# Diagonal of the depthwise-convolution weights written by DMAs from the third batch on, with the weights stored column-outermost

**Profile.** One profiled execution on the slowest core, in us unless ns is written; L12 is line 12 of the kernel. 1 busy time (PEld: TensorE's weight loads), 2 busy tenths in 40 slices (PEclk: granted clock), 3 DMA queues, 4 the chain that ended last, 5 costly groups with the idle time before them and its releaser, 6 DMA issues. The chain is left out here.

```text
span 1501.7 us, 24297 instructions; the slowest of 8 cores (1488.7 to 1501.7 us)
## 1 busy us (share of the span) xinstructions
PE 1395.1 (93%) x8208; PEld 1332.6 (89%) x8208; DVE 1149.6 (77%) x2089; ACT 970.7 (65%) x1449; POOL 630.0 (42%) x614
## 2 busy tenths in 40 slices
PE   6997999499999999999999999999886989699988
PEld 5997999379999999999999999998776989699988
DVE  7984665588888888888888888888956996355455
ACT  5553554048888888888888888887423563355432
POOL 6640232125555555555555555556704661000000
PEclk9998999569999999999999999999997999799977
DMA  4532785540050410502205013000085441210001
GB/s 129 124 83 64 216 260 203 126 95 5 5 99 7 82 24 3 102 7 56 49 5 102 5 29 77 6 7 6 11 250 158 119 127 33 56 32 17 16 32 48
DMA packets 109115, 107.97 MB, mean 72 GB/s; under 512 B 49584, under 2 KB 99776, under 8 KB 106688
## 3 DMA queue, kind: packets, MB, share of 16 engines
q1 hardware_dynamic: 108800, 105.09, 27.7%
q10 hardware_dynamic: 192, 1.33, 0.5%
HBM read 69.16 MB, written 37.16 MB: 71 GB/s over the span
## 5 line engine op out<-in xcount | busy, mean ns | idle before, releaser
L939 POOL TENSOR_TENSOR a_e_lo<-a_e_full,a_e_hi 128x384 fp32r<-128x384 f32 x432 | 451.9, 1046 | 364.7 <-ACT a_e_hi L949 348.3
L1026 DVE TENSOR_REDUCE a_mx_part<-a_ps_m 128x2 f32<-128x768 f32 x408 | 390.6, 957 | 99.6 <-PE a_ps_m L1126 93.1
L975 ACT ACTIVATE a_e_full<-a_ps_s 128x768 f32<-128x768 f32 x432 | 350.2, 811 | 103.1 <-PE a_ps_s L1144 88.7
L949 ACT ACTIVATE a_e_hi<-a_e_full 128x768 fp32r<-128x768 f32 x399 | 334.0, 837 | 0.0
L1144 PE MATMUL a_ps_s<-a_q,a_k_hi 97*128 97x384 f32 x864 | 294.1, 340 | 0.8 <-DVE a_mx_part L1026 0.8
L1144 PE MATMUL a_ps_s<-a_q,a_k_lo 97*128 97x384 f32 x864 | 293.3, 339 | 0.0
L1012 DVE TENSOR_TENSOR a_e_lo<-a_e_full,a_e_hi 128x384 fp32r<-128x384 f32 x432 | 252.0, 584 | 2.8 <-ACT a_e_hi L949 2.8
L1126 PE MATMUL a_ps_m<-a_k_hi,a_q 96*128 96x384 f32 x816 | 217.9, 349 | 19.7 <-DMA a_q<-q_lo 19.7
L1158 PE MATMUL a_ps_o<-a_e_hi,a_v 128*97 128x384 f32 x864 | 227.0, 344 | 6.7 <-DVE a_e_lo L1012 3.8
L1158 PE MATMUL a_ps_o<-a_e_lo,a_v 128*97 128x384 f32 x864 | 220.9, 337 | 0.0
L369 PE MATMUL c_acc<-c_x_split,c_band 128*128 128x288 f32 x864 | 158.0, 333 | 37.5 <-issue 13.8
(11 more groups left out here) (148 smaller groups left out, 1799.5 us busy)
## 6 DMA issues: line engine op xcount, KB each, us to landing
c_tap_raw<-in_taps SPq DMA_DIRECT2D x24, 288.0 KB, 6.3
local<-c_res SPq DMA_DIRECT2D x24, 288.0 KB, 3.5
v<-n_v SPq DMA_DIRECT2D x6, 1152.0 KB, 8.0
a_v<-v SPq DMA_DIRECT2D x8, 864.0 KB, 12.8
a_k_hi<-k_hi SPq DMA_DIRECT2D x15, 432.0 KB, 7.6
a_k_lo<-k_lo SPq DMA_DIRECT2D x15, 432.0 KB, 13.8
c_x_raw<-in_x SPq DMA_DIRECT2D x12, 288.0 KB, 6.8
n_xc<-in_x SPq DMA_DIRECT2D x6, 576.0 KB, 7.0
```

The costliest lines, as they stand in the source:

```text
L939: pool.tensor_tensor(e_lo[:, e, 1], e_full[:, e, 1], f32(e_hi[:, e, 1]), ALU.subtract).then_inc(lo_pool, 1)
L949: act.activation(e_hi[:, slot(par, n)], e_full[:, slot(par, n)], ACT.Copy).then_inc(e_hi_made, 1)
L975: act.activation(e_full[:, slot(par, n)], ps_s[:, n % 2, :, 0:CHUNK], ACT.Exp, scale=float(HD) ** -0.5).then_inc(e_made, 1)
L1026: dve.tensor_reduce(mx_part[:, par, t, 2 * pair:2 * pair + 2], max_bank(h, u), AX.X, ALU.max).then_inc(mx_red[u % 2], 1)
```

**Old kernel.**

- time, median of 3 (lowest to highest): 1500.26 us (1496.91 to 1501.71)
- the profiled execution, slowest core: 1501.7 us span
- TensorE matmul, weight load busy, whole span: 93%, 89%
- VectorE, ScalarE, GpSimd busy, whole span: 77%, 65%, 42%
- VectorE busy in 1220 to 1240 us (second convolution): 18.85 of 20 us
- VectorE busy in 1240 to 1260 us (its last batches): 16.71 of 20 us
- DMA share and rate in 1220 to 1240 us: 0.46, 131 GB/s
- one issue of a load on SyncE at the stage's start: 0.33 to 0.51 us

**Reference program.**

```python
# layer 0
local = lax.conv_general_dilated(x, conv_w, (1, 1), 'SAME', dimension_numbers=('NCHW', 'OIHW', 'NCHW'), feature_group_count=C)
local = local * inv[None, :, None, None] + (bn_beta - bn_mean * inv)[None, :, None, None]
...  # q, k, v from layernorm(x); q += layernorm(local); softmax attention; projection; x + out
# layer 1
y = lax.conv_general_dilated(x, dw_w, (1, 1), [(3, 3), (3, 3)], dimension_numbers=('NCHW', 'OIHW', 'NCHW'), feature_group_count=C)
y = y + dw_b[None, :, None, None]
...  # layernorm, 384 -> 1536, gelu, response norm, 1536 -> 384, residual
```

**Modification.** The taps are laid out by the host as [partition, batch, column, matrix], and `band` becomes [partition, buffer, column, part, matrix]. The 128 columns of one stationary matrix, which lay next to one another, are now 288 bytes apart (2 parts x 36 matrices x 4 bytes), while all of a channel's block, for both parts and all 36 matrices, is one run of 4,608 bytes on each of its 16 partitions. Batches 0 and 1 still fill both buffers by VectorE and ScalarE, zeros included. From batch 2 on eight DMAs of SyncE's queue, one for each channel, copy the split taps (72 KB each, 576 KB in all) from `tap` onto the diagonal. The order of loads and stores is changed with it, splitting runs two batches ahead in place of one, and the finishing of results trails by one batch in place of two.

```diff
-        tap_raw = sb("tap_raw", [P, RAW, BG, TAPS])
-        tap_hi = sb("tap_hi", [P, TB, BG, TAPS], F32R)
-        tap_lo = sb("tap_lo", [P, TB, BG, TAPS])
-        band = sb("band", [P, 2, 2, BG * OE, PC, PS], F32R)
+        tap_raw = sb("tap_raw", [P, RAW, PS, BG * OE])
+        tap = sb("tap", [P, TB, PS, 2, BG * OE], F32R)
+        band = sb("band", [P, 2, PC * PS, 2, BG * OE], F32R)
...
-            return band[:, n % 2, part, :, c, :]
+            return band[:, n % 2, c * PS:(c + 1) * PS, part]
...
+        def stationary(n, part, at):
+
+            return band[:, n % 2, :, part, at]
+
         def widened(eng, n):
 
-            at_least(eng, wide_act, (n + 1) * len(ON_ACT[0]))
-            at_least(eng, wide_dve, (n + 1) * len(ON_DVE[0]))
+            if n >= BY_ENGINE:
+                eng.wait_ge(band_in[n % 2], n // 2 * PC * 16)
+            elif n >= 0:
+                eng.wait_ge(wide_act, sum(len(on) for on in ON_ACT[:n + 1]))
+                eng.wait_ge(wide_dve, sum(len(on) for on in ON_DVE[:n + 1]))
...
+            def place(n):
+
+                sp.wait_ge(tap_lo_made, n + 1)
+                sp.wait_ge(conv_done, (n - 1) * BG)
+                for c in range(PC):
+                    rows = slice(c * PS, (c + 1) * PS)
+                    sp.dma_start(f32(band[rows, n % 2, rows]), f32(tap[rows, n % TB])).then_inc(band_in[n % 2], 16)
...
-            for n in range(1, BATCHES + 5):
-                if n < BATCHES:
-                    load(n)
-                if n == BATCHES and first is not None:
+            for n in range(1, RAW + 1):
+                load(n)
+            for n in range(BATCHES + 2):
+                if BY_ENGINE <= n + 1 < BATCHES:
+                    place(n + 1)
+                if n + RAW + 1 < BATCHES:
+                    load(n + RAW + 1)
+                if n == BATCHES - RAW and first is not None:
...
-                if n >= 5:
-                    store(n - 5)
+                if n >= 2:
+                    store(n - 2)
...
-            for n in range(BATCHES):
-                at = 0
-                for j, upto in enumerate(DVE_AFTER):
-                    for part, c in ON_DVE[n][at:upto]:
-                        widen(n, part, c)
-                    at = upto
-                    if n >= 2:
-                        finish((n - 2) * BG + j)
-                if n == 1:
-                    channel_affine()
-            for g in range(PG - 2 * BG, PG):
+            for n in range(BY_ENGINE):
+                for part, c in ON_DVE[n]:
+                    widen(n, part, c)
+            channel_affine()
+            for g in range(PG):
                 finish(g)
...
-                    pe.matmul(acc[:, g % BANKS, 0:2 * RUN], band[:, n % 2, 0, j * OE + oe].rearrange("p c s -> p (c s)"),
+                    pe.matmul(acc[:, g % BANKS, 0:2 * RUN], stationary(n, 0, j * OE + oe),
                               x_split[:, n % XB, j, :, o:o + RB, e:e + WB], start=oe == 0, stop=False)
...
-                    last = pe.matmul(acc[:, g % BANKS, 0:RUN], band[:, n % 2, 1, j * OE + oe].rearrange("p c s -> p (c s)"),
+                    last = pe.matmul(acc[:, g % BANKS, 0:RUN], stationary(n, 1, j * OE + oe),
                                      x_split[:, n % XB, j, 0, o:o + RB, e:e + WB], start=False, stop=oe == OE - 1)
...
-        return out.reshape(PG, P, TAPS).transpose(1, 0, 2)
+        return out.reshape(PG // BG, BG, P, BLOCKS * BLOCKS, PS).transpose(2, 0, 4, 1, 3).reshape(P, PG // BG, PS, -1)
```

More of the change, by code:

```diff
@@ L35 @@
 BLOCKS = 3
+BG = 4
 TAPS = BLOCKS * BLOCKS * PS
@@ L116, in conv_stage @@
 def conv_stage(nc, tag, src, taps, affine, dst, beside, of_channel, first=None):
-    BG = 4
     BATCHES = PG // BG
@@ L124, in conv_stage @@
     OE = BLOCKS * BLOCKS
+    BY_ENGINE = 2
     UNITS = [(part, c) for part in range(2) for c in range(PC)]
-    ON_ACT = [[(0, PC - 2), (0, PC - 1), (1, PC - 2), (1, PC - 1)]] + [UNITS[PC:PC + 4]] * (BATCHES - 1)
+    ON_ACT = [[(0, PC - 2), (0, PC - 1), (1, PC - 2), (1, PC - 1)], UNITS[PC:PC + 4]]
     ON_DVE = [[u for u in UNITS if u not in on_act] for on_act in ON_ACT]
-    ACT_AFTER, DVE_AFTER = (2, 3, 4, 4), (4, 8, 10, 12)
+    assert len(ON_ACT) == BY_ENGINE
     FIRST_BESIDE = 2
-    assert len(beside.cuts) + FIRST_BESIDE < BATCHES and BG == len(ACT_AFTER)
+    assert len(beside.cuts) + FIRST_BESIDE < BATCHES
     with ExitStack() as ctx:
@@ L155, in conv_stage @@
         tap_in = [sem(f"tap_in{k}") for k in range(RAW)]
+        band_in = [sem(f"band_in{k}") for k in range(2)]
         stored = [sem(f"stored{k}") for k in range(2)]
@@ L163, in conv_stage @@
         dst_v = dst.rearrange("o (n g c) (s r) -> (o n) (c s) g r", g=BG, c=PC, s=PS)
-        taps_v = taps.rearrange("p (n g) t -> n p g t", g=BG)
+        taps_v = taps.rearrange("p n s o -> n p s o")
         batch_norm = affine.shape[1] == 4
@@ L176, in wide, with widened_high_0 @@
         def wide(n, part, c):
-            return band[:, n % 2, part, :, c, :]
+            return band[:, n % 2, c * PS:(c + 1) * PS, part]
         def narrow(n, part):
-            return (tap_lo if part else f32(tap_hi))[:, n % TB].rearrange("p g (o s) -> p (g o) s", s=PS)
+            return f32(tap[:, n % TB, :, part])
+        def stationary(n, part, at):
+            return band[:, n % 2, :, part, at]
         def widened(eng, n):
-            at_least(eng, wide_act, (n + 1) * len(ON_ACT[0]))
-            at_least(eng, wide_dve, (n + 1) * len(ON_DVE[0]))
-        def widened_high(eng, n):
+            if n >= BY_ENGINE:
[3 more added lines that the diff above has]
+                eng.wait_ge(wide_dve, sum(len(on) for on in ON_DVE[:n + 1]))
+        def widened_high_0(eng):
             for done, units in ((wide_act, ON_ACT), (wide_dve, ON_DVE)):
-                at_least(eng, done, n * len(units[0]) + sum(part == 0 for part, c in units[n]))
+                eng.wait_ge(done, sum(part == 0 for part, c in units[0]))
         block = ctx.enter_context(nc.Block())
@@ L212, in _ @@
             sp.dma_start(par[:], affine).then_inc(par_in, 16)
-            for n in range(1, BATCHES + 5):
-                if n < BATCHES:
-                    load(n)
-                if n == BATCHES and first is not None:
+            for n in range(1, RAW + 1):
[6 more added lines that the diff above has]
+                if n == BATCHES - RAW and first is not None:
                     into, source, arrived = first
                     sp.dma_start(into, source).then_inc(arrived, 16)
-                if n >= 5:
-                    store(n - 5)
-                if 0 <= n - FIRST_BESIDE - 1 < len(beside.cuts):
-                    beside.load(sp, n - FIRST_BESIDE - 1)
+                if n >= 2:
+                    store(n - 2)
+                if 0 <= n - FIRST_BESIDE + 1 < len(beside.cuts):
+                    beside.load(sp, n - FIRST_BESIDE + 1)
             for k in range(2):
@@ L232, in taps_high @@
                 widened(act, n - TB)
-                act.activation(tap_hi[:, n % TB], tap_raw[:, n % RAW], ACT.Copy).then_inc(tap_hi_made, 1)
+                act.activation(tap[:, n % TB, :, 0], tap_raw[:, n % RAW], ACT.Copy).then_inc(tap_hi_made, 1)
             def x_high(n):
@@ L241, in widen @@
             def widen(n, part, c):
-                at_least(act, conv_done, (n - 1) * BG)
                 act.wait_ge(tap_lo_made if part else tap_hi_made, n + 1)
@@ L257, in _ @@
             x_high(0)
-            for n in range(BATCHES):
-                if n == 0:
-                    for part, c in ON_ACT[0][:2]:
-                        widen(n, part, c)
-                if n + 1 < BATCHES:
-                    taps_high(n + 1)
-                    x_high(n + 1)
+            for part, c in ON_ACT[0][:2]:
+                widen(0, part, c)
+            taps_high(1)
+            x_high(1)
+            for part, c in ON_ACT[0][2:] + ON_ACT[1]:
+                widen(int((part, c) in ON_ACT[1]), part, c)
+            if batch_norm:
+                act.wait_ge(par_in, 16)
+                act.wait_ge(eps_made, 1)
+                act.activation(tmp[:, 0], par[:, 3], ACT.Sqrt, bias=eps_bn[:, 0:1]).then_inc(bn_sd, 1)
+            for n in range(BATCHES):
+                if n + 2 < BATCHES:
+                    taps_high(n + 2)
+                    x_high(n + 2)
+                if n == 1:
+                    act.wait_ge(bn_dve, steps_bn)
                 if 0 <= n - FIRST_BESIDE < len(beside.cuts):
                     beside.round(act, n - FIRST_BESIDE)
[L267 to L270, removed]
-                    at = upto
-                    if n >= 2:
-                        finish((n - 2) * BG + j)
[L274 to L278, removed]
-                if n == 1:
-                    act.wait_ge(bn_dve, steps_bn)
-            for g in range(PG - 2 * BG, PG):
+                if n >= 1:
+                    for j in range(BG):
+                        finish((n - 1) * BG + j)
```

(15 more changed lines are left out.)

**Predicted.** The prediction took TensorE to bound the convolution stages, with VectorE close behind. From 1500.3 us it took off 13 us regained there, giving 1487 us; it forecast 1488 us, 8 times in 10 between 1479 and 1585 us.

**Outcome.** Run time went up by 10.7%.

| | before | after |
|---|---|---|
| median of four runs | 1500.99 us | 1660.86 us |
| the profiled execution, slowest core | 1501.7 us | 1657.7 us |
| mean granted TensorE clock, cores | 0.945 to 0.958 | 0.897 to 0.904 |

The changed kernel is slower: the ratio to the kernel before is 1.1074, 95% interval 1.1054 to 1.1094. One of the four runs of each kernel (1545.76 and 1703.37 us) was slower, with a lower granted clock on one die; it is in the median and not in the ratio.

The account below looks back on a forecast made before the run.

Parts of the forecast that it names:

- TensorE sets the time in the convolutions: Convolution stages: TensorE bounds the time at 2.38 us a group, with VectorE close behind, busy 18.85 of 20 us.
- the sum: Whole kernel: 1500.3 us less 13 us regained in the convolution stages gives 1487 us; nothing outside the stages moves.
- TensorE sits idle at the boundary of a batch because its weights are late: Convolution stages: TensorE idles 1.39 us at a batch boundary, because the next batch's weights are late.
- Of the 27 us that the stages take above 48 x 2.38 = 114.2 us each, half is regained, 13 us: Both convolution stages: dropping the widening of ten of twelve batches each regains 13 of some 27 us above pure cadence.
- Eight issues take 3.5 us and a landing 3 to 4 us more, within the 9.5 us in which the other buffer is in use: Each batch's 576 KB of copies: issues about 3.5 us, landing perhaps 3 to 4 us more, fitting within 9.5 us.
- the strongest way to the slower side: Convolution weight loads 288 bytes apart: 107 ns grows to 180 ns, 83 us more, about 1570 us; slower had chance 0.42.
- The unfavourable case: Convolution weight loads with spread columns: 180 ns each, a group 3.24 us, kernel about 1570 us; slower had chance 0.42.

**Why the prediction was wrong.**

The main cause of the outcome: the change stores the 128 columns of each stationary matrix 288 bytes apart, and TensorE's weight load, which takes 107 ns or less side by side, then takes 242 ns. With that read alone put into the kernel before, and no copies, the time went from 1502.88 to 1674.62 us; with the read put side by side in the changed kernel, and all copies kept, it was 1491.03 us. (In both, batch 0 also waits for all of its weights, 6 to 7 us more a stage, and the matrices read are not the block-diagonal ones.)

- "TensorE sets the time in the convolutions": right before and after. What the sum left out is that the weight load can set TensorE's pace. The low matmuls moved half the columns of the high ones, and were 107 ns apart and the high ones 158; once the load took 242 ns, both kinds were 242 ns apart, over 1728 matmuls.
- "TensorE sits idle at the boundary of a batch because its weights are late": supported. The row of that idle time names no releaser, but VectorE's last write of weights ahead of it ends at 1213.58 + 0.93 = 1214.51 us, 0.10 us before the matmul at 1214.61 us (the kernel before):

```profile
1213.58 0.93 DVE L293 TENSOR_SCALAR c_band<-c_tap_lo,of_channel 128x576 fp32r<-128x576 f32 x2
```

With the copies and the reads side by side no idle time is left inside a stage. The copies came in together with a new order of loads, splitting and stores, and no run parts the two.

- "Of the 27 us that the stages take above 48 x 2.38 = 114.2 us each, half is regained, 13 us": too small. The run that shows it has the copies and the reads side by side: there the stages of one core were 24.0 us shorter. The 27 us (28.7 by the two stretches, 12.2 and 16.5 us) were 13.8 us of idle time of TensorE, and some of the rest was its slower pace where the granted clock was lower. In the changed kernel the stages are 210.2 and 211.3 us long, against 48 x 4.35 = 208.8 us at its own cadence, so 1.4 and 2.5 us are left and 24.8 us are gone as well. But there the copies cannot be thanked: with the slow loads and no copies the stages took 421.9 us together, against 421.5 us with them. That the kernel with copies and reads side by side as a whole gained 11.9 us by the medians (14 us, 10 to 18, by the ratio of 0.9906), close to the forecast 13 us, is luck: its batch 0 waited some 12 us longer in the two stages.
- "Eight issues take 3.5 us and a landing 3 to 4 us more, within the 9.5 us in which the other buffer is in use": the outcome was right, with two terms missed in opposite ways. The eight issues of a batch took 4.8 to 6.4 us, and a copy landed 2.4 or 2.5 us (median) after its issue: some 7 to 9 us in place of 6.5 to 7.5. In the changed kernel a batch lasts 4 x 4.35 = 17.4 us, which leaves more room; with the reads side by side it lasts 9.5 us, and TensorE shows no wait for a copy there either.
- The step that failed is the sum, which took the load of weights 288 bytes apart at its old price and had no term for it. The prediction named this as the strongest way to the slower side, as 180 ns a load and 83 us in all, and gave slower 0.42; no row of the kernel before showed a spread load, and it forecast the gain. The load took 242 ns: 96 x (4.35 - 2.38) = 189.1 us more. Less the 24.8 us that were gone from the stages, that is 164.3 us, and the stages grew by 164.4 us. The unfavourable case had the mechanism right and its size wrong, by a factor of 189 / 83 = 2.3, and the range of 1479 to 1585 us, which covered that case, ended 76 us short.

The Trainium skill, "TensorE: Matmul & The Clock Gate", section "LDWEIGHTS (loading the stationary operand)", puts a load at the columns divided by 1.2, in ns, which is 107 ns for 128. The trace agrees for columns side by side, where the low matmuls are 107 ns apart. For columns 288 bytes apart the measurement, 242 ns, decides against it.

**What to carry to other kernels.**

Before a layout is changed for the writer's sake, ask what reads it and how often: here 20 batches were written with less work, and 1728 matmuls read each matrix with the columns apart. Where matmuls of half the moved columns are not twice as fast, as here with 107 against 158 ns, ask whether the weight load sets the pace, and let its columns share 16 bytes at least by twos. Weights interleaved by twos cost 0.08 us a group of 18 matmuls (2.46 against 2.38 us); by fours they cost 1.87 us.

**What the runs showed of the hardware.**

- A load of 128 float32r columns, spacing against time: 4 bytes at most 107 ns, 8 bytes at most 113 ns, 16 bytes 236 ns, 288 bytes 242 ns (the first two from the low matmuls, start to start). Between 16 and 288 bytes the distance hardly matters.
- The slow load does not follow TensorE's clock: 84 or 85 matmuls in 20 us at a granted clock of 0.67, 0.80 and 0.83, and 14 or 15 in 3 us at 1.2 as at 2.4 GHz. With columns side by side the clock did matter: 11 matmuls in 2 us at 1.2 GHz against 17 at 2.4 GHz. The granted clock fell while TensorE was busy for all of the 20 us of the window with matmuls 242 ns apart, and it fell in the same way without any copies (0.76 and 0.74 over the stages). The lower clock is a companion of the slow loads here, not their cause.
- 576 KB of copies a batch within on-chip memory, at a DMA share of 0.66, did not slow matmuls that read the other buffer of the same tile: 2.38 us a group with and without them.
- The stretch behind the second stage was 5.9 us shorter after the change, at a granted clock of 0.94 against 0.89, only because the core shown for the kernel before was one of two with that lower clock; its other six cores took 220 to 222 us there, the eight of the changed kernel 219 to 221 us. Why these two cores had the lower clock stays open.
